# One body of eight equal steps in place of two phases, in a two-layer transformer with nine sequences in flight

## The chip, the cores and the metric

The kernel runs on one core of one Trainium2 chip. The metric is the device time of one execution in microseconds (us) for the whole batch of 32 sequences. The core has five engines that run their own instruction lists and meet through semaphores: TensorE (PE in the profile; PEld is its weight load), VectorE (DVE), ScalarE (ACT), GpSimd (POOL) and SyncE (SP), which here only issues DMAs.

## The reference

A batch of 32 sequences of 256 tokens and 128 features goes through two layers, each an attention and a feed-forward block, all with a normalisation in front and a residual around. Every sequence is independent of the others.

```python
x = x + attn0(layernorm(x))   # 16 heads of 8, causal softmax, biases
x = x + moe(layernorm(x))     # 8 experts of 128, silu(gate) * up, all computed, weighted by a router
x = x + attn1(layernorm(x))   # 16 heads of 8, causal, distance slopes; p = ((s/(|s|+1) + 1)/2)^2 / sum
x = x + ffn1(layernorm(x))    # 128 -> 352 -> 128, inputs, weights and hidden rounded to fp4 in blocks of 16
```

The router gives each token a weight for each of the eight experts; here all experts are computed for all tokens, and their hidden values are multiplied by the weights. The second attention has no softmax: abs, a reciprocal (made as exp(-log)), a product and a square take its place.

## The kernel before, in words

The work is a software pipeline written out by hand. A function `body(i)` on each engine issues, in a fixed order, one stage of each of several sequences; `run_bodies` calls it for i from -2 to 35 (a hardware loop over pairs of bodies in the middle). In body i, `nx` = i+1 gets its queries, keys and maxima, `a0` = i is in the first attention, `f0` = i-1 in the experts, `a1` = i-2 in the second attention, `t1` = i-3 in its tail and the last layer's gate and up, and `f1` = i-4 in the last layer's down projection. Every engine executes its list in order, so a wait in the list holds all that stands behind it.

A body has two phases. In the first, eight pairs of heads of the first attention go through `scores0`, `exp_pair` and `mask_exp` (TensorE, ScalarE, POOL), beside `ups` and `downs` of the experts; scores use one PSUM tile (sc1), the experts the other (sc0). In the second phase eight pairs of the second attention go through `scores1`, `a1_abs`, `a1_rcp`, `g_pair` and `prob_pair`, which use sc0 and sc1 in turn and two reciprocal buffers, beside the sixteen heads of `max_scores` and `read_max` for the next sequence (the softmax's maxima, in two PSUM banks, one head each) and the chains of small matmuls in `between` (projection, router, last layer). They end with `gates`, which fill sc1 and sc0, and with `turn_max`. After `gates` ScalarE loads a table for silu and, at the end of the body (L852), the one for exp and log again.

Queries and keys are split into three bfloat16 parts (`split`, on VectorE: a subtraction, a cast, another subtraction, L984 to L990), written to DRAM by `keep_parts` and read back in another layout by `stack`, with 12 DMAs each attention. Normalisation takes its statistics on VectorE (`norm`) and is applied on POOL (`apply_norm`, L1255 to L1262). The second attention's rows of slopes and positions are written once into its key and query tiles at the start, by 24 DMAs (L320 to L330). The fp4 weights are rounded in `quantise_weights` on VectorE in the middle of body -1. A single bank (mm_b) serves most of the small matmuls, and a single one (ot) the values of both attentions.

Of the kernel before, what the change touches and what calls it, by code (L numbers as in the profile page):

```python
# [10 lines left out]
BF16 = mybir.dt.bfloat16  # L11
INT32 = mybir.dt.int32
ALU = mybir.AluOpType
# [3 lines left out]
P = 128  # L17
# [19 lines left out]
BLOCKS = ((0, 0, 3), (24, 1, 2), (40, 2, 1))  # L37
QK_ROWS = len(TERMS) * DH
ROWS = {"a0": 64, "a1": 64}
HALF = 64  # L40
VW = 32
# [8 lines left out]
LEAD, LAG = 2, 4  # L50

RING0, RING1, RRING = 4, 4, 2
# [3 lines left out]
HEADS_AT = ((0, 0), (1, 1), (1, 1), (1, 1), (1, 1), (1, 1), (1, 2), (2, 1))  # L56

QUANT_FIRST = 4
GATE_UP_AT = ((3, 0), (3, 1), (4, 0), (4, 1))
ROUTE_AT = ((5, 0), (5, 1), (6, 1))  # L60
HIDDEN_AT = ((6, 0), (6, 1), (7, 0))
# [16 lines left out]
def build(nc, B, x, wq0, wk0, wv0, bq0, bk0, bv0, wo0, bo0, wg, wu, wd, wr, temp,  # L78
          wq1, wk1, wv1, wo1, slopes, power, fg, fu, fd, out):
    ctx = ExitStack()  # L80
    with ctx:
# [30 lines left out]
        causal = sb("causal", [P, P], BF16)  # L112
        tri = sb("tri", [P, E, E])
# [13 lines left out]
        X = [sb("x_in", [P, TT, D]), sb("x_a0", [P, TT, D]), sb("x_f0", [P, TT, D]), sb("x_a1", [P, TT, D])]  # L127
# [7 lines left out]
        xT = [sb(f"xT{i}", [P, T]) for i in range(4)]  # L135
        parts, qk32, qkr, qkp, QS, KS, V, ots, rden, on, onT = {}, {}, {}, {}, {}, {}, {}, {}, {}, {}, {}
        for a in ("a0", "a1"):
            qk32[a] = sb(f"qk32_{a}", [P, 2 * T])
# [3 lines left out]

            QS[a] = [sb(f"QS_{a}_{k}", [P, PAIRS, T], BF16) for k in range(2 if a == "a0" else 1)]
            KS[a] = [sb(f"KS_{a}_{k}", [P, PAIRS, T], BF16) for k in range(2 if a == "a0" else 1)]
            parts[a] = nc.dram_tensor(f"parts_{a}", [2, 3, P, T], BF16).ap()


            V[a] = sb(f"V_{a}", [P, TT, H, VW])
# [15 lines left out]
        x3_kept = sb("x3_kept", [P, TT, D])  # L164
# [29 lines left out]
        OT = ps("ot", [P, 512])  # L194
        MX = ps("max_scores", [P, 2, 512])
        MA = MX[:, 0]
        MB = ps("mm_b", [P, 512])
        MM = {"a0": MA, "a1": MB}

# [7 lines left out]
        x_loaded = sem("x_loaded")  # L207
        xb_ready = sem("xb_ready")
# [7 lines left out]
        for a in ("a0", "a1"):  # L216
            for s in ("qk_made", "qk_copied", "parts_ready", "v_made", "v_ready", "parts_kept", "rows_landed", "split_step", "scored", "p_exp",
# [15 lines left out]
        x3_copied = sem("x_a1_kept")  # L233
# [8 lines left out]
        s_down = sem("f0_down_made")  # L242
        s_wts = sem("f0_weights_ready")
# [56 lines left out]
        def _(sp):  # L300
# [16 lines left out]
            for j in range(2):  # L317
                r = HALF * j + QK_ROWS
                for k in range(2):
                    sp.dma_start(KS["a0"][k][r:r + 3], ones3[:, 0:PAIRS]).then_inc(setup_rows, 16)  # L320
# [1073 lines left out]
```

## Time and profile before

| what | us |
|---|---|
| median of 3 runs | 2418.52 (2415.17 to 2419.66) |
| the profiled execution | 2426.51 |
| its span, first to last instruction | 2424.8 |
| mean granted TensorE clock | 0.776 |

The span is shorter than the execution by what lies around the first and last instruction. Busy times of the engines overlap and don't add up to the span. In the profile an instruction group names its line, engine, operation, output and inputs; DMA queues of SP are called SPq. A float32 matmul of the program appears as two MATMUL instructions.

### The profile page before, as it was taken

To read this page: it belongs to the slowest core of one execution; us is meant where nothing else is said; L and a number is where in the kernel's file an instruction comes from. 1 tells how busy PE (TensorE), PEld (TensorE's weight loads), DVE (VectorE), ACT (ScalarE), POOL (GpSimd) and SP (SyncE) were. 2 spreads that over 40 slices of the span, in tenths; PEclk is the share of its full clock that TensorE was granted. 3 is DMA by queue.
4 is the path that set the end of the run, shared out by engine and by line. 5 is a ranking of instruction groups with operands and counts; after the bars stand their busy time and mean duration, and the time that the engine had idled before them with its cause. 6 is when DMAs were issued, how large, how long until landed. Compare 5 with 4: busy or idle time off the path is not lost.

```text
span 2424.8 us, 41393 instructions
## 1 busy us (share of the span) xinstructions
PE 1862.7 (77%) x12299; PEld 1062.7 (44%) x12299; DVE 1644.8 (68%) x4091; ACT 1312.5 (54%) x2090; POOL 1375.6 (57%) x1550
## 2 busy tenths in 40 slices
PE   0787878777878888788787788788878788887654
PEld 0344444444444444454444444444444444444422
DVE  6455777777777777776776767677677767777543
ACT  0246655555565555455564556556555655555563
POOL 1245666655656655565665565566556656565552
PEclk9987787877877777876877877777788877778655
DMA  2021112221111121111112111112211111211100
GB/s 72 23 67 60 56 38 61 62 62 61 52 40 47 51 63 62 61 49 37 43 62 63 60 54 45 49 42 62 63 60 50 48 46 47 62 60 41 39 22 7
DMA packets 106099, 124.33 MB, mean 51 GB/s; under 512 B 19792, under 2 KB 89088, under 8 KB 101784
## 3 DMA queue, kind: packets, MB, share of 16 engines
q1 hardware_dynamic: 105880, 121.47, 16.2%
q8 instruction: 130, 2.13, 0.4%
q14 instruction: 89, 0.73, 0.1%
HBM read 90.86 MB, written 29.62 MB: 50 GB/s over the span
## 4 chain that ended last, share of the span: by engine, by line
PE 43%; DVE 20%; issue 15%; ACT 8%; POOL 8%; SPq 3%; DMA 3%; DVEq 0%; POOLq 0%; ACTq 0%
PE mm_b L587 7%; PE ot L517 5%; PE sc L558 4%; PE max_scores L456 4%; PE max_scores L458 3%; PE mm_b L605 3%; POOL work L1302 3%; PE max_scores L459 3%; DVE qkr_a L984 2%; PE sc L568 2%; PE sc L578 2%; PE sc L478 2%; POOL work L1276 2%; DVE work L1132 2%; PE mm_b L443 2%
## 5 line engine op out<-in xcount | busy, mean ns | idle before, releaser
L1276 POOL TENSOR_SCALAR_AFFINE_SELECT work<-work 128x512 f32<-128x512 f32 x512 | 354.9, 696 | 724.0 <-ACT work L742 455.4
L1010 DVE TENSOR_REDUCE mx<-max_scores 128x3 f32<-128x384 f32 x512 | 280.0, 553 | 229.0 <-PE max_scores L459 226.9
L1292 POOL TENSOR_TENSOR work<-work 128x768 f32<-128x768 f32 x256 | 375.3, 1466 | 21.3
L742 ACT ACTIVATE work<-sc 128x768 f32<-128x768 f32 x256 | 209.3, 818 | 271.8 <-PE sc L480 271.8
L517 PE MATMUL ot<-work,V_a 128*32 128x256 f32 (+1 forms) x4096 | 273.7, 396 | 79.6 <-POOL work L1276 74.7
L1041 DVE SCALAR_TENSOR_TENSOR work<-sc,work 128x768 f32<-128x768 f32 x256 | 243.7, 952 | 84.9 <-ACT work L757 76.0
L749 ACT ACTIVATE work<-sc,mhalf 128x768 f32<-128x768 f32 x256 | 230.5, 900 | 25.5 <-PE sc L480 25.2
L478 PE MATMUL sc<-QS_a,KS_a 64*128 64x256 bf16 x1024 | 169.2, 325 | 77.2 <-DVE work L1041 25.4
L578 PE MATMUL sc<-Wd,work 128*128 128x128 f32 x1024 | 165.1, 310 | 81.5 <-POOL work L1302 43.7
L1302 POOL TENSOR_TENSOR work<-work,wts_all 128x512 f32<-128x512 f32 x128 | 220.6, 1724 | 10.6 <-DMA wts_all<-wts_dram 8.2
L757 ACT ACTIVATE work<-work 128x768 f32<-128x768 f32 x256 | 215.7, 843 | 8.1
L755 ACT ACTIVATE work<-work 128x768 f32<-128x768 f32 x256 | 216.8, 847 | 4.2
L517 PEld LDWEIGHTS ot<-work,V_a 128*32 128x32 f32 x4096 | 122.1, 125 | 205.2 <-POOL work L1276 83.5
L456 PE MATMUL max_scores<-causal,identb 128*128 128x256 bf16 x512 | 182.9, 357 | 21.0 <-DVE mx L1010 12.9
L578 PEld LDWEIGHTS sc<-Wd,work 128*128 128x128 f32 x1024 | 139.4, 211 | 107.5 <-POOL work L1302 53.2
L459 PE MATMUL max_scores<-KS_a,QS_a 48*128 48x256 bf16 x512 | 183.8, 359 | 0.0
L568 PE MATMUL sc<-xT,Wu 128*128 128x256 f32 x512 | 160.6, 440 | 26.2 <-DVE work L1132 25.0
L587 PE MATMUL mm_b<-WguT,xT 128*128 128x352 f32 x256 | 173.2, 774 | 6.7 <-ACT xT L714 2.5
L558 PE MATMUL sc<-xT,Wg 128*128 128x256 f32 x512 | 168.0, 485 | 0.0
L778 ACT ACTIVATE work<-sc 128x1024 f32<-128x1024 f32 x64 | 65.5, 1023 | 174.6 <-PE sc L558 174.6
L478 PEld LDWEIGHTS sc<-QS_a,KS_a 64*128 64x128 bf16 x1024 | 51.2, 96 | 240.0 <-issue 112.7
L480 PE MATMUL sc<-QS_a,KS_a 64*128 64x128 bf16 x1024 | 134.3, 256 | 21.8 <-issue 21.8
(176 smaller groups left out, 3674.3 us busy)
## 6 DMA issues: line engine op xcount, KB each, us to landing
wts_all<-wts_dram SPq DMA_DIRECT2D x32, 1024.0 KB, 4.9
parts_a<-qkp_a SPq DMA_DIRECT2D x128, 192.0 KB, 2.3
QS_a<-parts_a SPq DMA_DIRECT2D x128, 96.0 KB
KS_a<-parts_a SPq DMA_DIRECT2D x128, 96.0 KB
QS_a<-parts_a SPq DMA_DIRECT2D x128, 64.0 KB
KS_a<-parts_a SPq DMA_DIRECT2D x128, 64.0 KB
x_in<-in_x SPq DMA_DIRECT2D x32, 128.0 KB, 2.1
QS_a<-parts_a SPq DMA_DIRECT2D x128, 32.0 KB
```

Source lines behind the costliest of these rows:

```text
L456: mm(diag, identb[:], causal[:, None, :].to_broadcast([P, 2, P]), start=True, stop=False, skip_group_check=True)
L459: last = mm(o[:, P:BLK], q[:, 0:P], k[:], start=False, stop=True, skip_group_check=True, tile_position=(lo, 0))
L478: mm(o[:, j, 0:T], k[j][:, 0:P], q[j][:], start=True, stop=True, tile_position=(HALF * j, 0))
L517: last = mm(o[:, 0:cols], V[a][:, t, h, :], src, start=g % 2 == 0 and t == 0, stop=g % 2 == 1 and t == 1, tile_position=(0, c), skip_group ...
L558: last = mm(o, Wg[:, e, :], xT[1][:], start=True, stop=True)
L578: last = mm(SC[0][:, t, 0:D], hg[:, e, t * P:(t + 1) * P], Wd[:, e, :], start=e == 0, stop=e == E - 1)
L587: mm(MB[:, 0:FH], xT[3][:, t * P:(t + 1) * P], WguT[:, g, :], start=True, stop=True).then_inc(f1_up, 1)
L1010: V_.tensor_reduce(mx3[:, h, :], MX[:, h % 2, 0:BLK].rearrange("p (b k) -> p b k", k=P), AX.X, ALU.max).then_inc(s_max_read, 1)
L1041: V_.scalar_tensor_tensor(PT["a1"][p % RING1][:], SC[(p + 1) % 2][:, :, 0:BLK], 0.5, rcp[p % RRING][:], ALU.max, ALU.mult).then_inc(s_g, 1)
L1276: return G.affine_select(out=z, in_=z, compare_op=ALU.is_ge, fill=fill, base=0, pattern=[[0, 2], [0, 2], [1, P]], channel_multiplier=-1)
L1292: ins = G.tensor_tensor(z[:], z[:], z[:], ALU.mult)
L1302: G.tensor_tensor(z, z, wts_all[:, :, 2 * u:2 * u + 2].rearrange("p t e -> p e t"), ALU.mult).then_inc(s_weighed, 1)
```

## The change

The two phases are gone. `body(i)` has eight steps p = 0 to 7 of one form: `scores0(a0, p)` of the first attention, one pair of the second attention, one pair of heads of maxima (from step 1; two in some steps), and links of all the other chains. The stages are spread further: `nx` = i+2, `mx` = i+1 (maxima), `a0` = i, `t0` = i-1 (first attention's tail and router, gates), `f0` = i-2 (up, down), `b1` = i-3 and `c1` = i-4 (second attention: pairs 0 to 3 in steps 4 to 7 of one body, pairs 4 to 7 in steps 0 to 3 of the next), `d1` = i-5, `f1` = i-6. LAG goes from 4 to 6, so bodies run from -2 to 37.

Memory: sc0 serves the first attention's scores and all expert matmuls, sc1 the second attention's scores alone; the reciprocal ring goes from two buffers to one. Each attention has its own value bank. The maxima, all small matmuls and half of the gates share a tile of two banks, MA and MB, which the order hands from one user to the next by waits. Query and key tiles are doubled for the second attention too; the kept residual rows x, x_f, x_a are doubled.

Engines: the first attention's causal mask is a bfloat16 matmul of a constant added in PSUM, and not POOL's select; maxima are computed for two heads side by side and read by one instruction; normalisation is applied on VectorE (POOL still makes the inverse deviation); the cast and second subtraction of the split go to POOL, and the first subtraction reads PSUM, so that the float32 copy of q and k by ScalarE is gone. The experts' products and up matmuls come in two halves of four experts instead of four of two, and their down projection in two halves added in turn. SP writes the parts in the layout wanted, twice where needed (6 DMAs), and reads them back in 4; constant rows lie in DRAM once; x is loaded a second time for the residual.

The fp4 weights are now rounded at the end of body -1 on VectorE.

```diff
-LEAD, LAG = 2, 4
-RING0, RING1, RRING = 4, 4, 2
+LEAD, LAG = 2, 6
+RING0, RING1, RRING = 4, 4, 1
+A1_AT = 4
...
+            def max_pair(n, par, p):
+                if p == 0:
+                    pe.wait_ge(at["a0", "rows_landed"], 16 * count(n, READS))
+                else:
+                    pe.wait_ge(s_max_read, count(n, PAIRS, p))
...
+                for j in range(2):
+                    diag = MX[:, j, 0:2 * T].rearrange("p (b k) -> p b k", k=T)[:, :, 0:P]
+                    mm(diag, identb[:], causal[:, None, :].to_broadcast([P, 2, P]), start=True, stop=False,
+                       skip_group_check=True)
+                for j in range(2):
+                    mm(MX[:, j, 0:P], q[j][:, P:T], k[j][:, 0:P], start=False, stop=False, skip_group_check=True,
+                       tile_position=(HALF * j, 0))
+                for j in range(2):
+                    last = mm(MX[:, j, P:BLK], q[j][:, 0:P], k[j][:], start=False, stop=True, skip_group_check=True,
+                              tile_position=(HALF * j, 0))
...
             def scores0(n, par, p):
                 if p == 0:
                     pe.wait_ge(s_m_landed, 16 * count(n, 2))
+                    pe.wait_ge(s_silu, count(n - 2, 2, 1))
+                    pe.wait_ge(at["a0", "p_exp"], count(n - 1, PAIRS))
+                    pe.wait_ge(s_comb, count(n - 3, 2))
                 else:
                     pe.wait_ge(at["a0", "p_exp"], count(n, PAIRS, p))
+                    if p in (1, 2):
+                        pe.wait_ge(s_h, count(n - 2, 2, p))
+                    if p in (4, 5):
+                        pe.wait_ge(s_comb, count(n - 2, 2, p - 3))
...
+            def scores1(n, par, q):
...
+                    pe.wait_ge(s_g, count(n, PAIRS, q))
...
```

TensorE's list for a body, in the changed kernel (step by step; every name is a call of the program, waits left out):

```
0  scores0(a0,0) scores1(c1,4) values(a0: t0,3) make_qk(b1) ups(f0,0) values(a1: c1,1)
1  scores0(1) scores1(c1,5) turn_x(0: nx) turn_out(t0) ups(f0,1) max_pair(0)
2  scores0(2) scores1(c1,6) values(a0,0) turn_normalised(t0) turn_x(3: d1) max_pair(1) make_qk(nx) make_v(mx) values(c1,2)
3  scores0(3) scores1(c1,7) project(t0) max_pair(2) downs(f0,0) f1_gate_up(d1) x2 max_pair(3)
4  scores0(4) scores1(b1,0) values(a0,1) f1_gate_up(d1) x2 max_pair(4) downs(f0,1) f1_turn(f1,0) values(c1,3) max_pair(5)
5  scores0(5) scores1(b1,1) turn_x(1: t0) f1_turn(f1,1) turn_out(c1) max_pair(6) make_v(b1) max_pair(7)
6  scores0(6) scores1(b1,2) values(a0,2) route(t0) turn_normalised(c1) f1_project(f1) turn_x(2: f0) values(b1,0) turn_max(mx)
7  scores0(7) scores1(b1,3) project(c1) gates(t0), first half in sc0, second in MA and MB
```

ScalarE's, VectorE's and SP's lists, and what VectorE and POOL exchange (the engine is named behind a #, the conditions `if active(...)` are not shown):

```diff
+                for p in range(PAIRS):            # ScalarE
+                        exp_pair(a0, p)
+                    if p < A1_AT:
+                            a1_rcp(c1, p + A1_AT)
+                    elif active(b1):
+                        a1_rcp(b1, p - A1_AT)
+                    if p == 0:
+                            copy_qk("a1", b1, MB)
+                            copy_out("a0", t0)
...
+                    if p == 7:
+                            route_weights(t0)
+                            silu_gates(t0, 0)
+                            silu_gates(t0, 1)
+                            A(fgr[:], fgr[:], ACT.Silu).then_inc(f1_silu, 1)
                 nc.scalar.preload_act_table_set("natural_log_exp_and_others")
...
+                    norm(0, nx, 0)                # VectorE, steps 0 to 1
+                    apply_norm(3, d1, odd)
+                some(quant_x, 5)
+                    rest("a1", b1, MB)
+                    hidden(f0, 0)
+                    g_pair(c1, 4)
+                run(quant_x)
+                    apply_norm(0, nx, 0)
+                    normalise("a0", t0)
+                some(quant_h, 1)
+                    hidden(f0, 1)
+                    g_pair(c1, 5)
+                some(quant_h, 2)
+                    read_max(mx, 0)
...
+                    read_max(mx, 7)               # VectorE, steps 6 to 7
+                    max_parts(mx)
+                    st = route_dist(t0)
+                    g_pair(b1, 2)
+                    f1_residual(f1, par, MA)
+                    residual("a1", c1, par, MB)
+                    norm(3, c1, par)
+                    g_pair(b1, 3)
+                    route_weights(t0, st)
+                if isinstance(i, int) and i == -1:
+                    quantise_weights()
...
+                    stack("a0", i + 1, 1 - par)   # SP
+                    load_residual(i - 1)
+                    spread_weights(i - 2)
+                    keep_parts("a1", i - 3)
+                    stack("a1", i - 3, 1 - par)
+                    load_x(i + 3)
+                    keep_parts("a0", i + 2)
+                    stack_max(i + 1, 1 - par)
+                    store(i - 6)
...
+            def apply_norm(i, n, par):            # VectorE
+                dve.wait_ge(rstd_ready[i], count(n))
+                dve.wait_ge(xh_turned[i], count(n - 1))
+                for t in range(TT):
+                    ins = V_.tensor_scalar(xh[i][:, t, :], X[i][par][:, t, :], mv[i][:, t, 0:1], rstd[i][:, t:t + 1],
+                                           ALU.subtract, ALU.mult)
...
+            def split(a, n):                      # POOL
+                pool.wait_ge(at[a, "rest_ready"], count(n))
+                pool.wait_ge(at[a, "parts_kept"], 16 * count(n - 1, WRITES))
+                settle(pool)
+                G.tensor_copy(qkp[a][:, 1], qkr[a][:]).then_inc(at[a, "split_step"], 1)
+                pool.wait_ge(at[a, "split_step"], count(n))
+                G.tensor_tensor(qkp[a][:, 2], qkr[a][:], qkp[a][:, 1], ALU.subtract).then_inc(at[a, "parts_ready"], 1)
```

## Rows read from the trace of the kernel before

**Rows 1.** The page's part 1: busy us (share of span) and instructions of each engine.
```profile
PE 1862.7 (77%) x12299; PEld 1062.7 (44%) x12299; DVE 1644.8 (68%) x4091; ACT 1312.5 (54%) x2090; POOL 1375.6 (57%) x1550
```
**Rows 2.** The page's part 4: the chain of waits, by engine.
```profile
PE 43%; DVE 20%; issue 15%; ACT 8%; POOL 8%; SPq 3%; DMA 3%; DVEq 0%; POOLq 0%; ACTq 0%
```
**Rows 3.** Timeline of ScalarE (start, us): the table load ending bodies 5 and 30.
```profile
429.83 1.28 ACT L852 ACT_TABLE_LOAD   x1
...
2205.97 1.28 ACT L852 ACT_TABLE_LOAD   x1
```
**Rows 4.** Windows: length, busy us of PE, PEld, DVE, ACT, POOL; clock; DMA; GB/s.
```profile
448.62:1803.05 1354.43, 1097.66 (x7299) 631.27 (x7298) 959.68 (x2376) 770.08 (x1236) 815.82 (x914) 0.77 0.17 54
...
1454.00:1474.00 20.00, 17.52 (x84) 7.58 (x88) 13.63 (x38) 13.32 (x20) 12.13 (x15) 0.50 0.13 41
1476.00:1490.00 14.00, 11.87 (x100) 6.88 (x100) 11.96 (x26) 11.38 (x20) 10.40 (x13) 1.00 0.00 0
```
**Rows 5.** Timeline of TensorE: values at the low clock; gates at the full, low clock.
```profile
1454.89 1.51 PE L517 MATMUL ot<-work,V_a 128*32 128x256 f32 x16 [1.78 <-POOL work L1276]
...
1488.77 1.99 PE L558 MATMUL sc<-xT,Wg 128*128 128x256 f32 x8
...
1494.53 3.78 PE L558 MATMUL sc<-xT,Wg 128*128 128x256 f32 x8
```
**Rows 6.** Groups by line and shape: count | busy us, mean ns | idle before.
```profile
L1276 POOL TENSOR_SCALAR_AFFINE_SELECT work<-work 128x512 f32<-128x512 f32 x512 | 354.9, 696 | 724.0 <-ACT work L742 455.4 <-DVE work L1041 268.5
L1010 DVE TENSOR_REDUCE mx<-max_scores 128x3 f32<-128x384 f32 x512 | 280.0, 553 | 229.0 <-PE max_scores L459 226.9
L1041 DVE SCALAR_TENSOR_TENSOR work<-sc,work 128x768 f32<-128x768 f32 x256 | 243.7, 952 | 84.9 <-ACT work L757 76.0 <-issue 4.2 <-PE ot L517 4.2
L749 ACT ACTIVATE work<-sc,mhalf 128x768 f32<-128x768 f32 x256 | 230.5, 900 | 25.5 <-PE sc L480 25.2
L742 ACT ACTIVATE work<-sc 128x768 f32<-128x768 f32 x256 | 209.3, 818 | 271.8 <-PE sc L480 271.8
L1262 POOL TENSOR_SCALAR xh<-x_a,mv,rstd 128x128 f32<-128x128 f32 x128 | 100.9, 795 | 15.8 <-POOL rstd L1257 15.8
L1132 DVE TENSOR_TENSOR work<-sc,work 128x512 f32<-128x512 f32 x128 | 87.5, 684 | 46.6 <-PE sc L568 46.4
L990 DVE TENSOR_TENSOR qkp_a<-qkr_a,qkp_a 128x512 bf16<-128x512 f32 x64 | 73.7, 1151 | 1.2
L984 DVE TENSOR_TENSOR qkr_a<-qk_a,qkp_a 128x512 f32<-128x512 f32 x64 | 73.1, 1141 | 75.0 <-ACT qkp_a L732 56.8 <-ACT qkp_a L730 18.1
L778 ACT ACTIVATE work<-sc 128x1024 f32<-128x1024 f32 x64 | 65.5, 1023 | 174.6 <-PE sc L558 174.6
L987 DVE CAST qkp_a<-qkr_a 128x512 bf16<-128x512 f32 x64 | 49.4, 772 | 0.1
L761 ACT COPY ots_a<-ot 128x512 f32<-128x512 f32 x64 | 37.5, 585 | 208.2 <-PE ot L517 208.2
L723 ACT ACTIVATE qk_a<-mm_b 128x256 f32<-128x256 f32 x64 | 21.1, 381 | 40.9 <-PE mm_b L434 40.9
L730 ACT ACTIVATE qkp_a<-max_scores,bk 128x256 bf16<-128x256 f32 x32 | 15.4, 482 | 0.0
L887 DVE TENSOR_TENSOR qv<-qv,qm 128x256 f32<-128x256 f32 x32 | 13.6, 426 | 1.1
```
**Rows 7.** A copy beside a POOL product (timeline), and its durations: min/median/max ns.
```profile
1489.46 1.67 POOL L1322 TENSOR_TENSOR hq<-fgr,fur 128x704 f32<-128x704 f32 x1 [0.96 <-ACT fgr L845]
1489.51 1.65 DVE L1019 COPY mx<-mx 128x16 f32<-128x16 f32 x1
...
L1019 DVE COPY mx<-mx x32: 165/884/1654, 74.0 to 2196.2; 128x16 f32<-128x16 f32 x32
```
**Rows 8.** SP's queue, timeline: first and last of 24 setup DMAs (start, us).
```profile
29.95 1.58 SPq L320 DMA_DIRECT2D KS_a<-ones  x2
...
45.87 0.67 SPq L330 DMA_DIRECT2D KS_a<-half_row  x1
```

More of the change, by code:

```diff
@@ L274, in run_bodies @@
         def run_bodies(eng, body):
-            last = B - LEAD
-            first = min(LAG + 1 + (last - LAG - 1) % 2, last)
+            last = B - LEAD - 1
+            first = min(LAG + (last - LAG) % 2, last)
             for i in range(-LEAD, first):
@@ L333, in keep_parts @@
+            sp.wait_ge(setup_rows, kept_rows)
             def keep_parts(a, n):
@@ L1170, in body, with some @@
-                for _ in range(QUANT_FIRST):
-                    next(quant_h, None)
+                def some(steps, k):
+                    for _ in range(k):
+                        next(steps, None)
+                if active(nx):
+                    norm(0, nx, 0)
+                if active(d1):
+                    apply_norm(3, d1, odd)
+                some(quant_x, 5)
+                if active(b1):
+                    rest("a1", b1, MB)
                 if active(f0):
                     hidden(f0, 0)
-                for _ in range(4):
-                    next(split1, None)
-                    next(quant_h, None)
@@ L1184, in body @@
-                for u in (2, 3):
-                    if active(f0):
-                        hidden(f0, u)
-                    next(split0, None)
-                run(split0)
+                if active(c1):
+                    g_pair(c1, 5)
+                some(quant_h, 2)
+                if active(mx):
+                    read_max(mx, 0)
+                some(quant_h, 2)
+                if active(mx):
+                    read_max(mx, 1)
+                if active(c1):
+                    g_pair(c1, 6)
@@ new lines, in body @@
+                if active(nx):
+                    rest("a0", nx, MA)
+                if active(mx):
+                    copy_v("a0", mx, odd, MB)
+                if active(t0):
+                    residual("a0", t0, odd, MB)
+                    norm(1, t0, odd)
+                if active(mx):
+                    read_max(mx, 2)
+                if active(f0):
+                    combine(f0, 0, par)
+                if active(c1):
+                    g_pair(c1, 7)
+                some(quant_h, 2)
@@ new lines, in body @@
+                if active(mx):
+                    read_max(mx, 3)
+                run(quant_h)
+                if active(t0):
+                    apply_norm(1, t0, odd)
+                if active(mx):
+                    read_max(mx, 4)
+                if active(f0):
+                    combine(f0, 1, par)
+                    norm(2, f0, par)
+                if active(b1):
+                    g_pair(b1, 0)
+                if active(mx):
+                    read_max(mx, 5)
+                if active(c1):
+                    normalise("a1", c1)
```

987 lines of the change are left out of this document (499 added, 488 removed).

## Prediction, made before the changed kernel ran

> **What bounds the kernel now.** I read the page's busy shares first [rows 1]: no engine is full; TensorE has 77%, VectorE 68%, the two others less. The chain of waits [rows 2] says the same in another way: TensorE 43%, VectorE 20%, and 15% that waits for nothing visible. So the kernel is bound by hand-overs between engines that work through written orders, not by one engine's load. The time is made body by body: ScalarE loads its exponential table once at the end of each, and from body 5's load at 429.83 to body 30's at 2205.97 there are 25 bodies [rows 3], 71.05 us each. Before that lie 430 us, behind it 219. The windows [rows 4] give the loads of 19 such bodies (1354.43 us): per body TensorE 57.8, VectorE 50.5, POOL 42.9, ScalarE 40.5. TensorE's granted clock is a mean of 0.77, made of two levels: 0.50 (1.2 GHz) over 20 us in which it was busy for 17.5, and 1.00 (2.4 GHz) over 14 us. At the lower level eight instructions of the gates take 3.78 us, at the higher 1.99 [rows 5].
>
> **What the change does to the loads**, per body.
> VectorE [rows 6] loses the cast and the second subtraction of the split, twice each: 2 x 0.77 + 2 x 1.15 = 3.8; the first subtraction reads PSUM instead, about 0.7 as two tensors of 512 with one in PSUM take (the 0.684 of the experts' product), against 1.14: 2 x 0.4 = 0.8 less. Maxima come in 8 reads of 768 instead of 16 of 384 at 0.55; a read of 768 is near 0.95 (what the 768-wide product takes), so 7.6 for 8.8. The experts' product in two of 1024 (1.2 each, the slope from 512 to 768 carried on) for four of 0.68: 0.3 less. One more 256-wide add, 0.4 more. It takes over the eight normalising instructions, 0.80 each on POOL; on VectorE nothing of that form is shown. Bounds: 0.17, what a 16-wide copy takes unhindered [rows 7], and 0.80. I take 0.25, half-way from the 16-wide to the 256-wide row at 0.43, plus a start: 2.0 more. Sum: 50.5 - 3.8 - 0.8 - 1.2 - 0.3 + 0.4 + 2.0 = 46.8.
> POOL loses 8 maskings of 0.70 (the first attention's mask becomes a TensorE matmul), those 8 x 0.80 and a 0.4 copy: 12.4; it gains two splits, between 1.4 each (VectorE's unhindered speed) and 4 (three POOL sweeps as slow as 1.3), taken 2.1: 42.9 - 12.4 + 4.2 = 34.7.
> ScalarE makes its q/k copies with three instructions instead of eight: four at 0.38 to 0.40 and four near 0.48 were 3.4; two of 0.48 and one of 0.59 (512 wide) are 1.6. So 38.7.
> TensorE gets 16 mask matmuls of 256 columns in bfloat16, and its maxima run two heads in the two row halves side by side, which saves 384 columns in each of 8 pairs: 4096 for 3072. Nothing, within 1 us.
> By loads alone everything gets lighter. That is the change's own case, and it isn't what decides.
>
> **What the new order costs.** Each step has waits on all sides, since sc0 now serves the first attention and all three expert matmuls, and sc1 and its single reciprocal buffer the second attention, without an alternate. I walk through one body, with 0.1 for each hand-over. Prices: exp 0.8; the second attention's abs 0.90, log and exp, each as wide as the 0.82 of the first exp, with gaps R 2.6; its product G 0.95; float32 matmuls 2.75 for the 1024 columns of four experts, between 1.99 and 3.78 (2.0 / 0.77 is 2.6, and TensorE's pauses inside groups come on top), others by columns; a pair of scores 0.6 with and 0.35 without mask; a pair of maxima 0.65; four heads' values 1.05 (1.51 at the low clock [rows 5]).
> - Step 0, 9.6: ScalarE still has a silu of 1.0, one of 0.8 and a table load of 1.3 of the last step (3.3 with gaps), then exp 0.8, R 2.6, the q/k copy 0.6, VectorE's subtraction 0.7 and only behind it the experts' product 1.2, for which scores 1 waits. The up matmuls (2.75) lie beside R.
> - Step 1, 9.1: G 0.95, the second half of x's quantisation 2.05 (five instructions of 0.3 to 0.43), normalising 0.5, then TensorE's queue: turning x 0.5, turning the output 0.9, up 2.75, product 1.2.
> - Step 2, 9.8: G, the scores behind it, R, two copies 0.8, maxima, their read 0.95, q/k 1.4, v 0.7, values 1.05: each waits for the one before, because MA and MB have changed hands.
> - Step 3, 9.0: scores 0.9, projection 0.7, residual, maxima, down 2.75, gate and up of the last layer 1.9, copy, maxima.
> - Step 4, 11.0: scores, exp, R, two copies 0.9, maxima, down 2.75, turning 0.6, values, maxima.
> - Step 5, 9.3: scores, exp, R, three copies 1.0, maxima, read, G, the four copies of v 0.6, maxima.
> - Step 6, 8.5: scores, exp, R, the router's exp 0.3, last projection 2.1, turning 0.5, values, turning the maxima. VectorE's parts of the maxima (2.2 unhindered) fit beside it.
> - Step 7, 7.7: scores 0.9, projection 0.7, the gates of both halves 5.5, in front of the next body's first scores.
> Sum 74.0, 3 over today's 71. A body in which every engine found its input ready would need TensorE's 54 to 58; I keep that as the lower bound of the walk, and the low clock's 87 below as the upper. About 35 of it is TensorE, 39 the others. With TensorE at the full clock all the time those 35 would be 25, and other chains come up: 66. At the lower clock all the time 35 becomes 48: 87.
>
> **Queues.** On SP each sequence now has 12 writes of parts (6 an attention, one tensor each time) for 4, 8 stacking reads for 24, and one more load, x again for the residual: 27 issues for 34 at some 0.65 each [rows 8], off every engine. I walked them too: the second attention's rows are written from step 1 (15 us) and needed at step 4 (38 us), the first's are written from step 3 and read in the next body's step 1; only the maxima's two copies, 1.6 to issue and some 2 to land after step 6, end inside step 7's gates. If that cover were gone they would cost about 1. POOL's split of the second attention waits behind the last layer's product and one probability pair, with over 15 us in hand.
>
> **The ends.** The pipeline is two sequences deeper: LAG 6 instead of 4 makes 40 bodies of 38, and only 24 (6 to 29) have every stage, today 27. The head up to body 5: SP issues 38 copies instead of 24 at 0.65 to 0.7 ahead of everything, 9 more; the weights' quantisation, today hidden behind those, now stands at the end of body -1 behind the first maxima: thirty instructions of 0.2 to 0.95, taken 13, and the turning behind it 4, 17; single-buffered maxima and steps that are mostly hand-overs with one or two stages active, some 24: 430 + 50 = 480. The tail: today five bodies in 219, 44 each; now eight, the first still near a full one, the last two near 13: 335. Together 480 + 24 x 74 + 335 = 2591, and 1.7 outside the span (the profiled execution took 2426.5 with a span of 2424.8): 2593. The profiled execution lay 8 over the median of the runs, so 2585. The same sum with 67.1 for a body gives today's time: that is the point of turning. (No change can be told from noise within 0.2%, 5 us.)
>
> **A rule weighed: the port.** The trace shows VectorE held by POOL: the 16-wide copy L1019 takes 165 ns at its shortest and 884 in the median, and once 1.65 us, ending with a POOL product that began 0.05 earlier [rows 7]. The change takes two long instructions an attention from VectorE, but gives it eight normalising ones that read and write SBUF, and POOL gets the split; what I priced at 0.25 could be held.
> The Trainium skill (SBUF — State Buffer, "SBUF: two separate sides") says that a VectorE instruction in a two-port mode or with two SBUF inputs and a GpSimd one take the shared pair as an exclusive lock for a whole instruction; these rows agree. By the rule each normalising group may wait out a POOL sweep, which is rival C; without it the sum above stands.
>
> **Rivals.**
> A, faster (0.25): the waits lie differently than I walked them, above all TensorE's clock. For: the dense expert matmuls are now spread over steps 0, 1, 3, 4 and 7, no stretch of idle TensorE is over 2.5 us in my walk, and every load is lower. Against: the stretch at 0.50 in [rows 4] was 88% busy and didn't rise, and it was made of maxima, values and last-layer matmuls as steps 2, 5 and 6 are. At 66 a body, with ends of 470 and 320 and the same -6 (1.7 outside the span, 8 off for the median): 470 + 24 x 66 + 320 - 6 = 2368. It decides for faster from 67.1 a body downwards.
> B, the low clock most of the time (0.12): TensorE is busy for 54 of 74, less than 57.8 of 71 today. Then 84 a body: 480 + 2016 + 350 - 6 = 2840.
> C, the port (0.13): four groups of normalising held for 0.7 each, on the path in steps 1, 4 and 5, and quantisation beside the weighing of 1.7: 3 a body, 77: 2657.
> D, nothing to measure (0.03): a body of 67.
>
> **Chances and range.** The forecast itself, 71 to 77 a body (2510 to 2655), has 0.47. Slower: 0.47 + 0.12 + 0.13 = 0.72, faster 0.25, same 0.03. The range takes C whole, part of A down to a body of 66.3 and B's near side: 2375 to 2730, which leaves 0.1 at either end.
>
> **What would show it.** Table loads at the body's end 74 us apart; ScalarE waiting for scores and VectorE for maxima at every step; POOL idle for over half; step 0 with exp 3.3 us behind its scores; three more bodies' worth of ramp. Wrong if: loads are 67 or less apart (the walk), the normalising instructions take over 0.6 (C), or the mean granted clock leaves 0.7 to 0.85 (A or B).

## The result, and the profile after

The changed kernel took 2638.9 us (median of 4 runs, 2636.5 to 2647.8) against 2418.5: a ratio of 1.092, interval [1.089, 1.095]. Its profiled execution has a span of 2646.0, against 2424.8 before, so 221 us are to be placed.

The page after, parts 1 and 4 (columns as in [rows 1, 2]):
```profile
PE 1715.1 (65%) x12811; PEld 1075.4 (41%) x12811; DVE 1681.8 (64%) x3976; ACT 1268.0 (48%) x1933; POOL 1118.7 (42%) x1136
...
PE 42%; DVE 25%; issue 15%; ACT 13%; SPq 2%; DMA 1%; POOL 1%; DVEq 0%; ACTq 0%; POOLq 0%
```
Against [rows 1] every engine but VectorE does less (TensorE's weight loads, PEld, stay about as they were), and in a longer span all have smaller shares. Against [rows 2] POOL has gone from the chain (8% to 1%); VectorE and ScalarE have taken its place (20% to 25%, 8% to 13%).

The timeline of ScalarE after: the table loads that end bodies 5 and 29, the counterpart of [rows 3] (a body's length is everywhere the distance between these loads); then the window over bodies 6 to 28, columns as in [rows 4]:
```profile
423.08 1.28 ACT L920 ACT_TABLE_LOAD   x1
...
2293.97 1.28 ACT L920 ACT_TABLE_LOAD   x1
...
423.08:2218.90 1795.82, 1210.14 (x9204) 768.38 (x9200) 1196.56 (x2784) 896.14 (x1381) 804.07 (x806) 0.79 0.23 67
```
The 24 full bodies take 1870.9 us, 77.95 each, against 71.05: 24 x 6.9 = 166 us of the loss. Head and tail take 423 and 352 us, where the kernel before has 430, 219 and one full body more (71): 775 for 720, the other 55. So three quarters of the loss are in the body and one quarter is at the ends, where the deeper pipeline fills and empties. Divided by 23 bodies, the window gives 52.6 us of TensorE per body, 52.0 of VectorE, 39.0 of ScalarE, 35.0 of POOL; its clock is 0.79, no lower than the 0.77 before.

The waits of the changed kernel (engine, line, who ended them: us in all, times, longest):
```profile
POOL work L1402 <- DVE work L1120: 1089.7, 250, 8.1
ACT work L812 <- PE sc L489: 709.7, 223, 17.6
PE mab L427 <- DVE xh L1054: 182.3, 29, 34.1
PE sc L483 <- DVE work L1212: 169.8, 60, 9.4
DVE stats L1042 <- issue: 55.7, 10, 6.3
```
POOL and ScalarE wait long for work, and TensorE waits twice for VectorE: for the normalised x (L427) and for the experts' product to free sc0 (L483). The last row is another thing: ten times VectorE stood for up to 6.3 us although nothing visible held it.

Groups of the changed kernel (columns as in [rows 6]):
```profile
L1394 POOL CAST qkp_a<-qkr_a 128x512 bf16<-128x512 f32 x64 | 44.9, 702 | 57.3 <-DVE qkr_a L1064 52.1 <-DVE qkr_a L1067 5.3
L1396 POOL TENSOR_TENSOR qkp_a<-qkr_a,qkp_a 128x512 bf16<-128x512 f32 x64 | 75.6, 1181 | 5.1
L1054 DVE TENSOR_SCALAR xh<-x_a,mv,rstd 128x128 f32<-128x128 f32 x128 | 42.0, 370 | 12.6 <-POOL rstd L1383 12.6
L1054 DVE TENSOR_SCALAR xh<-x_in,mv,rstd 128x128 f32<-128x128 f32 x64 | 29.9, 508 | 4.8 <-POOL rstd L1383 4.8
L955 DVE TENSOR_TENSOR qv<-qv,qm 128x256 f32<-128x256 f32 x32 | 51.6, 1612 | 1.1
L961 DVE TENSOR_TENSOR xh<-qv,qsc 128x256 f32<-128x256 f32 x32 | 38.6, 1205 | 1.1
L943 DVE TENSOR_SCALAR qinv<-qinv 128x16 f32<-128x16 f32 x32 | 33.5, 1046 | 1.1
L1089 DVE TENSOR_REDUCE mx<-mab 128x6 f32<-128x768 f32 x256 | 242.7, 948 | 154.6 <-PE mab L462 152.9
L1212 DVE TENSOR_TENSOR work<-sc,work 128x1024 f32<-128x1024 f32 x64 | 78.0, 1219 | 43.9 <-PE sc L582 43.9
L483 PE MATMUL sc<-causalT,identb 128*128 128x256 bf16 x512 | 119.3, 322 | 221.7 <-DVE work L1212 169.8 <-ACT work L844 38.2 <-issue 7.4
L483 PEld LDWEIGHTS sc<-causalT,identb 128*128 128x128 bf16 x512 | 32.4, 101 | 283.3 <-issue 254.6 <-ACT work L844 19.4 <-DMA QS_a<-mT 3.0
```
The quantisation's L955 takes 1612 ns on 128x256; the same instruction took 426 before (L887, last of [rows 6]).

The steps, in us from the start of one pair's scores (L483) to the next (medians; in step 0 the mean, 11.85, shows the long ones that follow a turn of the loop):

| step | 0 | 1 | 2 | 3 | 4 | 5 | 6 | 7 |
|---|---|---|---|---|---|---|---|---|
| walked | 9.6 | 9.1 | 9.8 | 9.0 | 11.0 | 9.3 | 8.5 | 7.7 |
| measured | 9.83 | 12.52 | 10.81 | 7.59 | 9.17 | 9.90 | 9.17 | 6.71 |

Bodies are of two kinds: 75.1 to 75.8 us where the loop runs on, 81.1 to 81.9 where it comes round (ten times). From the timeline of VectorE at such a turn, and of TensorE and VectorE in the step behind it (rows between them left out):
```profile
1435.83 0.17 DVE L1205 TENSOR_TENSOR wts<-wexp,wsum 128x16 f32<-128x16 f32 x1
1441.65 0.48 DVE L1042 BATCH_NORM_STATS2 stats<-x_in 128x6 f32<-128x128 f32 x2 [5.65 <-issue]
1444.08 1.34 DVE L943 TENSOR_SCALAR qinv<-qinv 128x16 f32<-128x16 f32 x1
1446.40 1.21 DVE L1212 TENSOR_TENSOR work<-sc,work 128x1024 f32<-128x1024 f32 x1
1449.46 1.65 DVE L955 TENSOR_TENSOR qv<-qv,qm 128x256 f32<-128x256 f32 x1
1453.07 1.00 DVE L1054 TENSOR_SCALAR xh<-x_in,mv,rstd 128x128 f32<-128x128 f32 x2
1454.12 0.69 PE L427 MATMUL mab<-ident,xh 128*128 128x128 f32 x2 [5.03 <-DVE xh L1054]
1455.46 3.61 PE L582 MATMUL sc<-xT,Wu 128*128 128x256 f32 x8
1459.11 1.23 DVE L1212 TENSOR_TENSOR work<-sc,work 128x1024 f32<-128x1024 f32 x1 [1.43 <-PE sc L582]
1460.48 0.38 PE L483 MATMUL sc<-causalT,identb 128*128 128x256 bf16 x2 [0.92 <-DVE work L1212]
```
Read it from below: the next scores (L483) wait for the product, the product for the up matmuls (L582), these stand in TensorE's list behind the turning (transposing) of x (L427), and that waits for the normalising (L1054), which stands in VectorE's list behind the quantisation. The timeline of POOL in the same microseconds:
```profile
1443.72 1.67 POOL L1437 TENSOR_TENSOR hq<-fgr,fur 128x704 f32<-128x704 f32 x1
...
1449.36 1.47 POOL L1414 TENSOR_TENSOR work<-work 128x768 f32<-128x768 f32 x1
```
The 16-wide L943 begins within the last layer's product (1443.72 to 1445.39) and ends at 1445.42, 0.03 behind it; L955 begins 0.1 behind L1414 and ends 0.3 behind its end.

ScalarE, at the same turn, goes from the table load that ends the body to the next body's first exp without a pause (its timeline):
```profile
1433.88 1.28 ACT L920 ACT_TABLE_LOAD   x1
1435.17 0.81 ACT L812 ACTIVATE work<-sc 128x768 f32<-128x768 f32 x1
```
The kernel before stands at its loop's turn too, for 3.0 us; its timeline of VectorE and its waits:
```profile
1567.71 0.17 DVE L1125 TENSOR_TENSOR wts<-wexp,wsum 128x16 f32<-128x16 f32 x1
1570.89 0.89 DVE L866 TENSOR_REDUCE qmax<-hq 128x44 f32<-128x704 f32 x1 [3.00 <-issue]
...
DVE qmax L866 <- issue: 32.0, 11, 3.3
```

### The profile page after: what moved, and what is told of

It reads as the page before. It is cut to its first block, busy times and chain, and to the rows that moved or that the text cites. A ratio compares the mean times of both kernels' runs of the same rounds, so it can differ in the third digit from the quotient of the medians.

```text
span 2646.0 us, 41373 instructions
## 1 busy us (share of the span) xinstructions
PE 1715.1 (65%) x12811; PEld 1075.4 (41%) x12811; DVE 1681.8 (64%) x3976; ACT 1268.0 (48%) x1933; POOL 1118.7 (42%) x1136
## 4 chain that ended last, share of the span: by engine, by line
PE 42%; DVE 25%; issue 15%; ACT 13%; SPq 2%; DMA 1%; POOL 1%; DVEq 0%; ACTq 0%; POOLq 0%
PE ot_a L528 6%; PE sc L594 5%; ACT work L818 4%; PE mab L456 4%; ACT work L820 4%; PE sc L582 3%; PE mab L612 3%; DVE work L1212 3%; DVE mx L1089 3%; PE sc L483 3%; PE sc L486 2%; PE mab L442 2%; DVE qv L955 2%; DVE work L1120 2%; DVE xh L1054 2%
## 5 line engine op out<-in xcount | busy, mean ns | idle before, releaser
L1402 POOL TENSOR_SCALAR_AFFINE_SELECT work<-work 128x512 f32<-128x512 f32 x256 | 169.4, 662 | 1089.7 <-DVE work L1120 1089.7
L1414 POOL TENSOR_TENSOR work<-work 128x768 f32<-128x768 f32 x256 | 384.3, 1501 | 21.3
L1089 DVE TENSOR_REDUCE mx<-mab 128x6 f32<-128x768 f32 x256 | 242.7, 948 | 154.6 <-PE mab L462 152.9
L528 PE MATMUL ot_a<-work,V_a 128*32 128x256 f32 (+1 forms) x4096 | 275.0, 397 | 9.7 <-POOL work L1414 9.7
L456 PE MATMUL mab<-causal,identb 128*128 128x256 bf16 x512 | 117.5, 318 | 246.6 <-ACT fur L851 62.9
L483 PE MATMUL sc<-causalT,identb 128*128 128x256 bf16 x512 | 119.3, 322 | 221.7 <-DVE work L1212 169.8
L427 PE MATMUL mab<-ident,xh 128*128 128x128 f32 x256 | 69.6, 365 | 210.0 <-DVE xh L1054 182.3
L582 PE MATMUL sc<-xT,Wu 128*128 128x256 f32 x512 | 169.3, 490 | 23.7 <-ACT work L812 23.6
L528 PEld LDWEIGHTS ot_a<-work,V_a 128*32 128x32 f32 x4096 | 122.5, 127 | 140.2 <-issue 98.5
L1380 POOL TENSOR_SCALAR veps<-mv 128x2 f32<-128x2 f32 x128 | 38.6, 302 | 282.1 <-DVE mv L1046 274.5
L794 ACT COPY xT<-mab 128x256 f32<-128x256 f32 x128 | 47.0, 367 | 215.9 <-PE mab L427 215.9
L582 PEld LDWEIGHTS sc<-xT,Wu 128*128 128x128 f32 x512 | 127.0, 259 | 56.5 <-ACT work L812 33.8
L483 PEld LDWEIGHTS sc<-causalT,identb 128*128 128x128 bf16 x512 | 32.4, 101 | 283.3 <-issue 254.6
```

Of the source, the lines that this page charges most:

```text
L456: mm(diag, identb[:], causal[:, None, :].to_broadcast([P, 2, P]), start=True, stop=False, skip_group_check=True)
L483: mm(o[:, j, P:BLK], identb[:], causalT[:, None, :].to_broadcast([P, 2, P]), start=True, stop=False, skip_group_check=True)
L528: last = mm(o[:, 0:cols], v[:, t, h, :], src, start=g % 2 == 0 and t == 0, stop=g % 2 == 1 and t == 1, tile_position=(0, c), skip_group_ch ...
L582: last = mm(SC[0][:, e // 2 % 2, (e % 2) * T:(e % 2 + 1) * T], Wu[:, e, :], xT[1][0][:], start=True, stop=True)
L1089: V_.tensor_reduce(mx3[:, 2 * p:2 * p + 2, :], MX[:, :, 0:BLK].rearrange("p j (b k) -> p j b k", k=P), AX.X, ALU.max).then_inc(s_max_read, 1)
L1414: ins = G.tensor_tensor(z[:], z[:], z[:], ALU.mult)
```

## The experiments

Times are medians; ratios are against runs of the kernel before that were made beside each experiment (2424 to 2426). "-58" means 58 us under the changed kernel's 2638.9.

**The loop's turn.** In the changed kernel and in the one before, all bodies are written out.
```diff
-            if first < last:
-                with eng.Fori(first, last - 1, 2) as i:
...
+            for i in range(-LEAD, B + LAG):
+                body(i, i % 2)
```


> The changed kernel with all 40 bodies written out, no hardware loop; the work is the same. In the changed kernel's trace the bodies alternate: 75.2 us where the loop runs on, 81.7 us where it comes round (ten times), and VectorE then starts its first instruction of the body 5.6 us after the last one with nothing to wait for. Theory L: coming round costs this. Then 2638.9 - 10 x 6.4 = 2575. Rival (the stall is VectorE's instruction supply as such, or a wait that the profile doesn't show): it stays, 2639 within 5, or is spread over all bodies.

> The kernel before with all 38 bodies written out, no hardware loop. Its bodies also alternate, 69.9 and 72.7 on average, over eleven turns of the loop. Theory L: 2418 - 11 x 2.8 = 2388, and the change's loss against an unrolled kernel before becomes 187 and not 220. Rival: the alternation comes from the two halves' buffers, and nothing changes: 2418.


Measured: 2580.7 (1.064 [1.062, 1.066]; -58) with all bodies at 75.1, and 2374.3 (0.980 [0.978, 0.981]; 51 under the 2425.5 beside it) with bodies of 67.5 to 70.4, 68.8 in the mean; the rows with "stats <- issue" and "qmax <- issue" are gone. The turn is a real loss in both, and for that reason little of the difference: 206 us still lie between the two, of 220 (213 against the 2425.5).

**The place of the normalising.** First it is given back to POOL, behind the inverse deviation, as before; then, in another kernel, the normalising of x stays on VectorE but stands in front of the quantisation's second half.
```diff
-                run(quant_x)
                 if active(nx):
                     apply_norm(0, nx, 0)
+                run(quant_x)
```


> The changed kernel with one part undone: the eight normalising instructions of a body are back on POOL, behind the inverse deviation that they need. Theory P (rival C of the prediction, the port): what VectorE loses by being held beside POOL goes down, faster by 1 to 3 a body, 2565 to 2615. Theory H (the hand-overs decide): on VectorE two of them took 0.75 to 1.0, on POOL they take 1.6, and three of the four groups stand on the path to a turn, so 0.6 to 0.8 each is added: 2 a body, 2690.

> The changed kernel with one call moved on VectorE: the two instructions that normalise the new sequence stand ahead of the second half of x's quantisation instead of behind it; everything stays on VectorE. It tells apart why putting normalisation back on POOL gave 115 us. Theory Q (the place in VectorE's queue: turning x, and behind it the output's turn, the up matmuls and scores 2, waited for the quantisation): step 1 falls from 12.5 to 9, 3.5 a body, 2545. Theory P (the port: what is on VectorE is held by POOL's instructions wherever it stands): 2639 within 15.


Measured: 2523.6 (1.040 [1.037, 1.042]; -115) and 2569.8 (1.060 [1.055, 1.064]; -69). The first missed both theories on the good side. Its steps 0 and 1 fall from 9.83 to 8.68 and from 12.52 to 8.49, the others stay. Its groups of VectorE:
```profile
L955 DVE TENSOR_TENSOR qv<-qv,qm 128x256 f32<-128x256 f32 x32 | 51.6, 1612 | 1.1
L943 DVE TENSOR_SCALAR qinv<-qinv 128x16 f32<-128x16 f32 x32 | 6.0, 186 | 13.2 <-issue 11.8 <-DVE qinv L940 0.8
```
L955 is held as long as ever, and 115 us are won all the same. But this edit does three things at once: it changes the queue, takes 3.2 us of normalising per body off VectorE, and with it L943 falls from 1046 to 186 ns (0.9 us a body). The second kernel changes the queue alone: it moves one call within VectorE's list. The second half of x's quantisation takes as long as before (five instructions, 4.4 us for 4.5, with the holds spread otherwise), and step 1 falls to 9.27 all the same, while step 4 gets 1.5 longer; a body is 3.2 shorter. The time is 25 over the theory of the queue and 69 under that of the port. So the place in the list is worth some 69 us, and the hold matters by standing ahead of what TensorE waits for; how the other 46 divide between VectorE's work and the holds is open.

**The order in step 1.** The up matmuls go in front of the turning of x, and the product in front of the quantisation's rest. The edit also holds the move of the kernel just shown: the normalising stands in front of that rest here too.
```diff
+                        if active(f0):
+                            ups(f0, 1)
                         if active(nx):
...
-                run(quant_x)
-
                 if active(nx):
                     apply_norm(0, nx, 0)
+                some(quant_x, 2)
+                if active(f0):
+                    hidden(f0, 1)
+                run(quant_x)
```


> The changed kernel with step 1 in another order: TensorE issues the second half of the up matmuls ahead of turning x and the first attention's output, and VectorE makes the second half of the experts' product ahead of the rest of x's quantisation and the first attention's division. Step 1 took 12.5 us, from scores 1 to scores 2, with that work in front of the product. Theory H (the written order of hand-overs decides): by the same walk step 1 becomes 6.5 (scores 0.6, exp 0.8, up 2.75, turns 1.4, maxima 0.65), of which step 2 gives a part back, as the division is later: 2 to 5 a body, 2510 to 2590. Rival (an engine's load or TensorE's clock is the bound): no change, 2639.


Measured: 2581.4 (1.064 [1.062, 1.066]; -57). Step 1 falls to 7.34, but step 2 rises to 13.46 and step 4 to 10.76: of 5.2 us won in one step 3.0 are left in the body (75.0 for 77.95), and head and tail are together 8 longer. The normalising's move alone gave 69 and a body of 74.8. So the up matmuls first and the earlier product add nothing to it: they carry the wait from step 1 into step 2, and the kernel is 12 us slower than with the move alone. What they would give without that move wasn't measured. Its group of the quantisation's subtraction:
```profile
L955 DVE TENSOR_TENSOR qv<-qv,qm 128x256 f32<-128x256 f32 x32 | 15.9, 496 | 0.1
```
In this order L955 takes 496 ns for 1612, with the same operands (880 with the normalising's move alone).

**What one operation in the pair's chain is worth.** The mask's matmuls are left out (the first attention is then not causal in its diagonal blocks); in the other kernel the logarithm of the second attention is left out (its reciprocal then becomes exp(-|s|)). Neither kernel computes the reference; they only price an operation.
```diff
-                masked = a == "a0"
+                masked = False
...
-                A(r, r, ACT.Ln, bias=1.0).then_inc(s_log, 1)
```


> The changed kernel without the 16 mask matmuls of the first attention's scores in a body; the first attention is then not causal in its diagonal blocks. I had costed them at nothing, as TensorE's load hardly changes. Theory H (scores are on the chain in every step, so what is in front of their last matmul is paid eight times): the mask takes 0.33 to 0.54 a step in the trace, 2.6 to 4.3 a body, and with the partial bodies 70 to 110: 2530 to 2570. Rival (TensorE waits anyway): 2639 within 10.

> The changed kernel without the logarithm of the second attention's reciprocal (its values become exp(-|s|)): eight ScalarE instructions of 0.85 fewer a body, nothing else changed. Theory H: the three ScalarE instructions are on the path in steps 2, 4, 5 and 6 (copies of the small matmuls stand behind them in ScalarE's queue), so 4 x 0.87 = 3.5 a body and about 100 in all, 2540; some more if step 0's copy of q and k is later than the product too. Rival (TensorE's work at its mean clock is the bound, ScalarE is busy for 48%): 2639 within 15.


Measured: 2591.7 (1.068 [1.064, 1.073]; -47) and 2525.2 (1.045 [1.040, 1.050]; -114). The mask is worth 1.7 us a body (76.3 for 77.95), less than its theory; the log 4.2 (73.7), of its 6.7 us busy: ScalarE's chain of four functions is on the path for most pairs. The rest of the 47 and 114 us is at the ends.

**The parts in the old order.** The kernel before with the first attention's mask on TensorE, alone and with all bodies written out; then also with the cast and second subtraction of the split on POOL, at the heads of two of its steps.
```diff
+                if masked:
+                    for j in range(2):
+                        mm(o[:, j, P:BLK], identb[:], causalT[:, None, :].to_broadcast([P, 2, P]), start=True, stop=False,
...
+                G.tensor_copy(qkp[a][:, 1], qkr[a][:]).then_inc(at[a, "split_step"], 1)
```


> One part of the change done alone in the kernel before: the first attention's causal mask is added by a bfloat16 matmul in front of the scores, and POOL's 8 selects of 0.70 a body are gone. Theory G (a part can be good and the new order bad): values and the weighing of the experts no longer wait behind POOL's masks, 0 to 1.5 a body faster, and the matmuls cost 0.2 to 0.4 in each of eight short pairs, so 2380 to 2460, about 2420. Rival (TensorE at 77% is the bound of the kernel before): all 16 come on top, 3 a body, 2520.

> The kernel before with two edits together: the first attention's mask goes onto the scores by TensorE, as in the changed kernel, and all bodies are written out instead of looped. Each alone left 2374 to 2375 us of 2424. Theory that the two are separate (the mask takes work off POOL in every body, writing out takes away the stall of VectorE at each turn of the loop): 2375 less about 48, so 2325 to 2335 us, bodies of about 66.5 all alike. Rival, that both shorten the same wait: no better than 2365.

> The kernel before with TensorE's mask and written-out bodies, as in the run before this one, and one more part of the change: the cast and the second subtraction of the split go from VectorE to POOL. Theory that VectorE's queue sets the body: 3.8 us less on VectorE in each body, 0 to 1 us of it seen, so 0 to 35 us below that run (2295 to 2330). Rival, that POOL's weighing and probabilities come later behind it: 0 to 40 us above that run.


Measured: 2375.3 (0.980 [0.977, 0.984]), 2361.8 (0.973 [0.969, 0.978]) and 2461.2 (1.014 [1.009, 1.018]). The mask on TensorE is a gain in the old order, larger than its theory, and overlaps with the loop's turn (48 and 51 alone, 65 together: nearly the rival's case, which said no better than 2365). The split on POOL costs 99 us, far outside both theories. The timeline of POOL in that kernel:
```profile
1375.96 0.43 POOL L1315 COPY x_kept<-x_a 128x256 f32<-128x256 f32 x1
1387.15 1.08 POOL L1270 CAST qkp_a<-qkr_a 128x512 bf16<-128x512 f32 x1 [10.75 <-DVE qkr_a L982]
1388.31 1.31 POOL L1272 TENSOR_TENSOR qkp_a<-qkr_a,qkp_a 128x512 bf16<-128x512 f32 x1
1394.45 0.61 POOL L1270 CAST qkp_a<-qkr_a 128x512 bf16<-128x512 f32 x1 [4.83 <-DVE qkr_a L982]
```
POOL stands for 10.8 and 4.8 us in front of its new work (498 us over all 64 casts), and its weighing is queued behind. The work itself is little dearer than on VectorE (2.1 us an attention for 1.7). So I put the loss down to the wait, which moved onto a queue that had something else to do; a kernel with the split at other places of POOL's list, which could show it, wasn't tried. In the changed kernel the same cast waits for 57 us in all (L1394 above); what having the split on POOL costs or gives there wasn't measured.

**The new order with its parts put right.** The changed kernel with the normalising on POOL, the up matmuls first and all bodies written out; and the same with the mask back on POOL as well.


> The changed kernel with three edits together: the normalisations run on POOL (alone -115 us), the feed-forward's up products stand first in their step (alone -58) and all bodies are written out (alone -58). If the wait of the normalising in VectorE's queue and the loop's turn are separate losses: 2524 less 64, near 2460, and 2440 if the order of the steps gives some as well; bodies of about 70 us. The kernel before took 2424, so this order still loses by its depth at both ends. Rival, that the new order by itself is no loss: 2420 or less.

> The changed kernel with normalisations on POOL, up products first and bodies written out, as in the second run of this batch, and the first attention's mask back on POOL, as in the kernel before. Leaving the mask out of the changed kernel gave 47 us. Theory that TensorE's 512 short mask products are what costs: 20 to 60 us below the second run. Rival, that the values then wait for POOL, as they did in the kernel before, whose TensorE mask gave 48 us: 0 to 50 us above the second run.


Measured: 2484.9 (1.025 [1.020, 1.030]) and 2412.9 (0.995 [0.993, 0.997]). The first is 25 over its theory: the three edits alone gave 115, 57 and 58, together 154. The 57 held the normalising's move, and with that on POOL nothing of it is left: the bodies of the kernel with the normalising on POOL alone are 71.2 where the loop runs on, and here, with the up matmuls first as well, 71.2. At its ten turns of the loop the former has 75.9, so without them it would come to some 2523.6 - 48 = 2476 (an estimate), 9 under what was measured here. The second is 72 under the first, more than its theory. So the TensorE mask that gains 48 us in the old order costs 72 in the new one, 2.8 a body. The windows over the full bodies, of the first, of the second, and of the old order with its mask on TensorE and bodies written out (columns as in [rows 4]):
```profile
421.73:2129.82 1708.09, 1256.17 (x9604) 789.45 (x9600) 1100.01 (x2713) 937.64 (x1440) 983.98 (x1033) 0.81 0.26 73
```
```profile
414.26:2055.34 1641.08, 1156.18 (x9218) 754.40 (x9217) 1134.43 (x2713) 940.03 (x1440) 1104.12 (x1225) 0.83 0.26 76
```
```profile
438.54:2139.99 1701.45, 1393.36 (x10000) 806.55 (x9998) 1236.57 (x3123) 1012.34 (x1625) 933.16 (x996) 0.82 0.18 55
```
The first two hold 24 bodies, 71.2 and 68.4 us each; the third 25, 68.1 each. In the new order POOL has the time for the mask (1104 busy of 1641); in TensorE's list it stands between a freed sc0 and the scores, and leaving it out altogether gave 47 us above, so I take that to be where it hurts; the place itself wasn't varied. The largest gain is in step 4, 10.7 to 8.7 us from one exp to the next (medians; 1.3 of the body's 2.9 in the means), and why there was not separated. The second and third kernel have almost equal bodies and spans of 2410.9 and 2355.8. Of those 55 us 8 are 24 x 0.3 in the body; the ends make 47 (414 + 356 = 770 against 439 + 216 + 68 = 722).

## Why the prediction came out as it did

It said 2585 us and slower, and 2639 was measured: the sign held, as did the two places of the loss (a longer walk in the body, and depth at both ends), while several terms of the sum missed, some of them against each other. The reason that it gave for the longer walk is not borne out: "Each step has waits on all sides, since sc0 now serves the first attention and all three expert matmuls", with sc1 and a single reciprocal buffer for the second. The last kernel above keeps all of that and has bodies of 68.4, against 68.8 in the kernel before with its bodies written out. What the runs show as making the body long is where the normalising and the mask stood; what the shared tiles cost by themselves, and whether other parts of the change give it back, no run separates.

**The body's 74.0** was 77.95. Without the loop's turn it is 75.1, so the walk as a sum was good to 1 us, by luck in part. The step that failed is step 1: "the second half of x's quantisation 2.05 (five instructions of 0.3 to 0.43), normalising 0.5, then TensorE's queue". The queue was seen, its first members were mis-sized: the five instructions take 0.28, 0.70, 1.61, 0.70 and 1.21, together 4.5 for 2.05, and the pair of normalising ones 1.0 for 0.5, where I carried durations over from an order in which POOL does other things at that moment. Step 1 took 12.5 for 9.1 and step 2 1.0 more; steps 3, 4 and 7 were priced 1.4, 1.8 and 1.0 too high. The two experiments on the normalising show that its place in VectorE's list costs 69 us of the 220, and having it on VectorE at all 115, the largest single piece.

**The loop's turn** is missing from the walk. Its row was there to be found in the kernel before, 11 waits for "issue" of 3 us. I took it along inside the 71.05 and then walked a new body without it; in the new body it costs 58 us in all.

**VectorE's load** (46.8 priced, 52.0 measured). The eight normalising instructions take 4 x 0.37 + 2 x 0.51 + 2 x 0.34 = 3.2 for the 2.0 priced; the two quantisations take 15.7 for 10.9 before, 4.8 more (3.5 of it in that of x), which I had at nothing. Read of the maxima (0.948 for 0.95) and product (1.22 for 1.2) were right. So were POOL (35.0 for 34.7, with the split at 1.9 for 2.1) and ScalarE (39.0 for 38.7). TensorE's "Nothing, within 1 us" was wrong: 52.6 for 57.8. By the groups of the two traces the matmuls of the maxima, two heads side by side, are busy for 266 us in place of 501 (7.3 less a sequence) and the last layer's gate and up for 96 in place of 173, while the mask adds 119.

**The mask** stood in the walk at 0.25 a pair, 2.0 a body (my later expectation says that it had been costed at nothing; that holds for the loads alone), and leaving it out gave 1.7 a body. What I missed is its other side: in the kernel before values wait for POOL's mask [rows 5], and taking it off POOL was a gain; in the new order it should have stayed there (72 us).

**The port, rival C.** Its trigger, normalising over 0.6 us, didn't come (0.34 to 0.51), but holds there were, one list entry further on. L943 and L955 end with POOL's instruction, as above, and L955 falls from 1612 to 496 ns in another order of VectorE's list. For L955, which has two SBUF inputs, the trace agrees with the Trainium skill (SBUF — State Buffer, "SBUF: two separate sides"), by which a VectorE instruction with two SBUF inputs or in a two-port mode and a GpSimd one that reads SBUF lock each other out of the shared port pair for a whole instruction; whether L943, with one input, runs in such a mode no trace shows. The rival looked for it at the instructions that moved; it came at those that stayed.

**The ends.** Head 423 for 480: of its three additions the initial DMAs and the weights' quantisation together showed as 17 us of the 26 priced (body -1 ends at 93 us, before at 76), and the "some 24" for hand-overs in a thin pipeline failed: bodies 0 to 5 are together 23 us shorter than before, not longer. Tail 352 for 335: eight bodies of 72 falling to 11, priced a little low. The two maxima copies stayed hidden in the gates, as priced: TensorE's weight loads for the scores waited 3.0 us for them in the whole run (the last entry of the PEld row of L483).

**Rivals A and B.** The clock was 0.79 in the window, in neither rival's direction. A was wrong for this kernel; the later runs show how near it could have come. With normalising and mask left on POOL and all bodies written out the new order reaches 68.4 a body, 0.4 under the old order with its mask on POOL as well (68.8) and 0.3 over it with the mask on TensorE (68.1).

So the account of the 220 us: with all bodies written out in both kernels 206 are left. Of these 24 x 6.2 = 149 are in the body (75.1 against 68.8), of which nothing is left when normalising and mask return to POOL (68.4, with the up matmuls first, which by the bodies above gave nothing); and 58 are at the ends (47 to 58 in the three pairs of kernels compared), which every kernel of this order pays. The remaining 14 are 7 for the loop's turn, dearer in the new body, and 7 by which the kernel before itself lay apart between runs (2418.5 and 2425.5). The body of eight equal steps, with these parts on their old engines, is neither clearly longer nor shorter than the old one. The fastest kernel measured is the old order with TensorE's mask and the bodies written out: 2361.8, 2.7% under the kernel before.

## What to carry to other kernels

Moving an operation to a less loaded engine also moves its wait into that engine's list: name what is queued behind it before counting the microseconds saved (normalising on VectorE cost up to 115 us, the split on POOL 99, though neither made an engine the fullest). An experiment that moves two things prices neither: the new order of step 1 looked worth 57 us, but the normalising's move, which went with it, gave 69 alone. One edit can have opposite signs in two orders, so try the parts of a large rewrite alone in the old one: the mask on TensorE was worth 2% there. And a deeper pipeline pays for its depth once per launch, some 50 us of 2400 here, which the steady body has to earn first.

## What the runs showed that was not expected

A hardware loop's turn is not free: VectorE stood 5.6 us at each of 10 turns in the changed kernel and 3.0 us at each of 11 in the one before, while ScalarE went on without a pause; writing the bodies out took 58 and 51 us away. TensorE shows some of it: at a turn its first scores begin 0.3 to 1.7 us behind the end of the first gates' silu, in other bodies mostly 0.06. Why VectorE most and ScalarE not is open. What VectorE does in that time the profile doesn't show beyond the word "issue".

A 16-wide VectorE instruction took 1046 ns in the mean in one order of POOL's work and 186 in another; a duration read in one schedule holds for that schedule only.
